# An out-projection of plain f32 products in place of three rounded ones, in an attention and tree-FFN kernel

## What was changed

The tiles wo_hi, wo_lo, at_hi and at_lo go. ScalarE copies ps_o once, into the plain f32 tile at_f, and TensorE multiplies it by wo_f, the f32 weights as they were loaded: two products a quad where there were six. VectorE's at_lo goes, and so do the rounding (ScalarE) and the split (VectorE) of the weights in slot 0. The semaphore at_kept, which ScalarE counts up, stands where at_rounded and at_split stood. (Left out below: the declarations of the semaphores.)

```diff
@@ -81,8 +81,6 @@
         rw_lo = sb("rw_lo", [DM, LEAVES], f32r)
-        wo_hi = sb("wo_hi", [P, PAIRS, DM], f32r)
-        wo_lo = sb("wo_lo", [P, PAIRS, DM], f32r)
         lw = sb("lw", [P, LC, DM])
...
@@ -117,8 +115,7 @@
         pt_sb = [sb(f"pt_sb{i}", [P, 2, BLOCKS]) for i in range(TBUF)]
-        at_hi = [sb(f"at_hi{i}", [P, 2, SEQ], f32r) for i in range(2)]
-        at_lo = [sb(f"at_lo{i}", [P, 2, SEQ], f32r) for i in range(2)]
+        at_f = [sb(f"at_f{i}", [P, 2, SEQ]) for i in range(2)]
 
...
@@ -359,7 +353,7 @@
 
-                wait(pe, at_split, q, turn, LOOP)
+                wait(pe, at_kept, q, turn, LOOP)
                 for j in range(2):
...
@@ -373,18 +367,15 @@
 
             def project_out(q, turn):
                 b, n, i = q // QUADS, 2 * (q % QUADS), q % 2
-                wait(pe, at_rounded, q + 1, turn, LOOP)
-                wait(pe, at_split, q + 1, turn, LOOP)
+                wait(pe, at_kept, q + 1, turn, LOOP)
                 if q == 0:
-                    pe.wait_ge(wo_split, 1)
+                    pe.wait_ge(loaded_out, 3 * 16)
                 if n == 0:
 
                     wait(pe, out_made, b, turn, 2)
-                for k, (w, at) in enumerate(((wo_hi, at_hi), (wo_lo, at_hi), (wo_hi, at_lo))):
-                    for j in range(2):
-                        last = nc.tensor.matmul(ps_w[:, 0:SEQ], w[:, n + j, :], at[i][:, j, :],
-                                                start=(n + j == 0 and k == 0), stop=(n + j == PAIRS - 1 and k == 2),
-                                                skip_group_check=True)
+                for j in range(2):
+                    last = nc.tensor.matmul(ps_w[:, 0:SEQ], wo_f[:, n + j, :], at_f[i][:, j, :],
+                                            start=(n + j == 0), stop=(n + j == PAIRS - 1), skip_group_check=True)
                 last.then_inc(wo_done, 1)
 
             def transpose_out(b, turn):
...
@@ -511,8 +502,7 @@
                 V.tensor_copy(lw_hi[:], lw[:]).then_inc(lw_rounded, 1)
                 split_weights(lw_hi[:], lw_lo[:], lw[:], lw_rounded, lw_split)
 
-            def split_out_weights():
-                split_weights(wo_hi[:], wo_lo[:], wo_f[:], wo_rounded, wo_split)
+            def make_out_bias():
                 dve.wait_ge(loaded_out, 3 * 16)
                 V.tensor_tensor(out_bias[:], bo_b[:], wb_b[:], ALU.add).then_inc(out_bias_made, 1)
 
...
@@ -577,14 +567,6 @@
                     wait(dve, pv_done, QUADS * (b - 1), turn, LOOP)
                 V.tensor_tensor(v_sb[b % 2][:, t, c * VH:(c + 1) * VH], ps_x[:], bv_b[:, c * VH:(c + 1) * VH],
                                 ALU.add).then_inc(v_kept, 1)
-
-            def split_attended(q, turn):
-                i = q % 2
-                wait(dve, at_rounded, q + 1, turn, LOOP)
-                wait(dve, wo_done, q - 1, turn, LOOP)
-                V.tensor_tensor(at_lo[i][:].rearrange("p j q -> p (j q)"), ps_o[:],
-                                at_hi[i][:].bitcast(f32).rearrange("p j q -> p (j q)"), ALU.subtract)\
-                    .then_inc(at_split, 1)
 
             def split_leaves(b, turn):
                 wait(dve, leaft_rounded, b + 1, turn, 2)
...
@@ -612,8 +594,6 @@
                     finish(b - 2, turn)
-                if is_quad(q - V_LAG):
-                    split_attended(q - V_LAG, turn)
                 if is_quad(q - T_LAG):
...
@@ -632,7 +612,7 @@
                 if q == 0:
-                    split_out_weights()
+                    make_out_bias()
 
...
@@ -673,10 +653,6 @@
                 A.activation(lw[:].rearrange("p c m -> p (c m)"), ps_o[:, 0:LC * DM], ACT.Copy,
                              scale=float(0.5 ** DEPTH)).then_inc(lw_kept, 1)
 
-            def round_out_weights():
-                act.wait_ge(loaded_out, 3 * 16)
-                A.activation(wo_hi[:], wo_f[:], ACT.Copy).then_inc(wo_rounded, 1)
-
             def keep_transposed(p, turn):
                 wait(act, pt_done[1], p + 1, turn, PLOOP)
                 wait(act, pv_done, (p - TBUF) // 2 + 1, turn, LOOP)
...
@@ -703,11 +679,11 @@
                 A.activation(qk[i][:, 1, :], ps_t[:, SEQ:2 * SEQ], ACT.Identity, bias=bkt[:, n:n + 1])\
                     .then_inc(qk_kept, 1)
 
-            def round_attended(q, turn):
+            def keep_attended(q, turn):
                 wait(act, pv_done, q + 1, turn, LOOP)
                 wait(act, wo_done, q - 1, turn, LOOP)
-                A.activation(at_hi[q % 2][:].rearrange("p j q -> p (j q)"), ps_o[:], ACT.Copy)\
-                    .then_inc(at_rounded, 1)
+                A.activation(at_f[q % 2][:].rearrange("p j q -> p (j q)"), ps_o[:], ACT.Copy)\
+                    .then_inc(at_kept, 1)
 
             def keep_sum(b, turn):
                 wait(act, wo_done, QUADS * (b + 1), turn, LOOP)
...
@@ -736,7 +712,7 @@
                 if is_quad(q - V_LAG):
-                    round_attended(q - V_LAG, turn)
+                    keep_attended(q - V_LAG, turn)
                 if is_quad(q):
...
@@ -752,7 +728,6 @@
                     keep_lw()
-                    round_out_weights()
 
             round_projection_weights(0)
             round_projection_weights(1)
```

More of the change, by code:

```diff
@@ L148, in attention_and_tree_ffn @@
         wv_split = sem("wv_split")
-        wo_rounded = sem("wo_rounded")
-        wo_split = sem("wo_split")
         lw_made = sem("lw_made")
@@ L194, in attention_and_tree_ffn @@
         pv_done = sem("pv_done")
-        at_rounded = sem("at_rounded")
-        at_split = sem("at_split")
+        at_kept = sem("at_kept")
         wo_done = sem("wo_done")
```

## The program it belongs to

```python
xn = _layernorm(x, axis=-1)                                   # x: (32, 256, 128) f32
# attention
Q = jnp.einsum('hmd,bsm->bshd', W_Q, xn) + b_Q                # K, V alike
QK = jnp.einsum('bqhd,bkhd->bhqk', Q, K)                      # causal: -inf above the diagonal
soft = jax.nn.softmax(QK_masked / math.sqrt(D_HEAD), axis=-1)
attn = jnp.einsum('bhqk,bkhd->bqhd', soft, V)
multi_head = attn.reshape(attn.shape[0], attn.shape[1], NUM_HEADS * D_HEAD)
attended = jnp.einsum('em,bqe->bqm', W_O, multi_head) + b_O   # the out-projection
# tree
gate = jax.nn.sigmoid((xn @ Wq.T) @ routers.T)                # 255 nodes
ret = _leaf_probs(gate) @ leaf_values                         # 256 leaves
x = x + attended + ret @ Wout_w.T + Wout_b
```

## Baseline

| | before |
|---|---|
| time, median of 3 (lowest to highest) | 1007.82 us (1007.49 to 1008.42) |
| the profiled execution | 1008.84 us, its span 1007.0 us |
| granted TensorE clock, mean | 0.996 |
| TensorE products (PE) | busy 986.9 us, 98% |
| TensorE weight loads (PEld) | busy 843.4 us, 84% |
| ScalarE (ACT) | busy 876.7 us, 87% |
| VectorE (DVE) | busy 732.6 us, 73% |
| GpSimd (POOL) | busy 624.1 us, 62% |
| chain that ended last | PE 96%, ACT 1%, DMA 1%, DVE 1%, issue 1% |
| PE's waits for other engines | 16.4 us in all; the load of wkt 8.2 us, ACT qk (L703) 5.3 us |
| PE products of the out-projection, L385 | six of 128x256 a quad, 279 to 283 ns each as recorded |
| ACT at_hi, L709 | 128 of 592 ns |
| DVE at_lo, L585 | 128 of 687 ns |

### One profiled run, no edit

How to read it: one execution, slowest core, us unless ns; L and a number is a source line. 1 busy time by engine, 2 the same in 40 slices (tenths; PEclk the granted TensorE clock), 3 DMA queues, 4 the chain that set the end, 5 groups by cost and what they waited for, 6 DMA issues and landing times.

```text
span 1007.0 us, 35421 instructions
## 1 busy us (share of the span) xinstructions
PE 986.9 (98%) x11030; PEld 843.4 (84%) x11030; DVE 732.6 (73%) x3149; ACT 876.7 (87%) x3049; POOL 624.1 (62%) x909
## 2 busy tenths in 40 slices
PE   5899999999999999999999999999999999999998
PEld 4688888888888888888888888888888888888886
DVE  4777777777777777767777777877777777777764
ACT  4889889889888989888998898998888888899895
POOL 1666566656666656666666666665666565666563
PEclk9999999999999999999999999999999999999999
DMA  4000000000000000000000000000000000000000
GB/s 136 7 8 12 12 8 8 8 11 11 9 8 6 11 11 12 6 11 6 11 11 11 7 11 6 11 11 12 6 9 8 11 11 11 7 6 11 7 7 12
DMA packets 23505, 12.49 MB, mean 12 GB/s; under 512 B 4592, under 2 KB 22768, under 8 KB 23408
## 3 DMA queue, kind: packets, MB, share of 16 engines
q1 hardware_dynamic: 23408, 11.55, 4.8%
HBM read 7.35 MB, written 4.19 MB: 11 GB/s over the span
## 4 chain that ended last, share of the span: by engine, by line
PE 96%; ACT 1%; DMA 1%; DVE 1%; issue 1%; SPq 1%; DVEq 0%; ACTq 0%
PE ps_o L367 19%; PE ps_s L335 16%; PE ps_s L322 16%; PE ps_w L385 9%; PE ps_t L281 8%; PE ps_t L283 6%; PE ps_t L282 6%; PE ps_x L281 4%; PE ps_x L283 4%; PE ps_x L282 4%; PE ps_w L421 2%; PE ps_x L411 1%; PE ps_w L393 1%; DMA bv_b<-in_bv 1%; PE ps_x L429 1%
## 5 line engine op out<-in xcount | busy, mean ns | idle before, releaser
L798 POOL TENSOR_TENSOR p_sb<-p_sb,inv 128x256 f32<-128x256 f32 (+1 forms) x512 | 413.6, 829 | 295.3 <-DVE inv L527 295.3
L691 ACT ACTIVATE p_sb<-p_sb,low 128x128 f32<-128x128 f32 (+1 forms) x1024 | 457.2, 453 | 66.7 <-DVE low L536 66.2
L536 DVE CUSTOM_DVE_ANT_0 p_sb<-ps_s,mask 128x128 f32<-128x128 f32 (+1 forms) x1024 | 301.9, 351 | 131.8 <-PE ps_s L322 126.8
L691 ACT ACTIVATION_READ_ACCUMULATOR p_sb<-p_sb,low 128x1 f32 x1024 | 201.2, 196 | 0.0
L367 PE MATMUL ps_o<-pt_sb,v_sb 128*64 128x256 f32 (+1 forms) x2048 | 194.7, 332 | 0.2 <-DVE pt_sb L522 0.2
L367 PEld LDWEIGHTS ps_o<-pt_sb,v_sb 128*64 128x64 f32 x2048 | 126.8, 136 | 75.4 <-issue 37.9
L335 PE MATMUL ps_s<-ident,p_sb 128*128 128x128 f32 x1536 | 188.9, 273 | 0.2 <-DVE low L536 0.2
L322 PE MATMUL ps_s<-qk 64*64 64x128 f32 (+3 forms) x4096 | 171.7, 304 | 1.1 <-ACT qk L703 1.0
L335 PEld LDWEIGHTS ps_s<-ident,p_sb 128*128 128x128 f32 x1536 | 170.8, 140 | 0.9 <-issue 0.7
L281 PE MATMUL ps_t<-xt_hi,wqk_hi 128*128 128x256 f32 x512 | 158.7, 310 | 5.3 <-ACT qk L703 5.3
L283 PE MATMUL ps_t<-xt_hi,wqk_lo 128*128 128x256 f32 x512 | 144.9, 283 | 0.0
(11 more groups left out here) (85 smaller groups left out, 1383.4 us busy)
## 6 DMA issues: line engine op xcount, KB each, us to landing
xin<-in_x SPq DMA_DIRECT2D x64, 64.0 KB, 2.3
out<-res SPq DMA_DIRECT2D x64, 64.0 KB, 2.1
wqt<-in_wq_t SPq DMA_DIRECT2D x2, 256.0 KB, 3.3
wkt<-in_wk_t SPq DMA_DIRECT2D x2, 256.0 KB, 4.6
wv_f<-in_wv SPq DMA_DIRECT2D x1, 512.0 KB, 6.7
bv_b<-in_bv SPq DMA_DIRECT2D x1, 512.0 KB, 8.2
wo_f<-in_wo SPq DMA_DIRECT2D x1, 512.0 KB, 4.0
lvt<-in_leaf_values_t SPq DMA_DIRECT2D x1, 128.0 KB, 2.8
```

What stands on the lines that cost most here:

```text
L536: last = V.tensor_tensor_reduce(p_sb[p % PBUF][:, h, lo:hi], ps_s[p % 2][h][:, lo:hi], mask[:, lo:hi], 1.0, MASKED, ALU.add, ALU.min, low[ ...
L691: last = A.activation(p_sb[p % PBUF][:, h, lo:hi], p_sb[p % PBUF][:, h, lo:hi], ACT.Exp, bias=low[p % LBUF][:, h, t:t + 1], scale=-1.0, ac ...
L798: last = G.tensor_tensor(s[:, :, lo:hi], s[:, :, lo:hi], r[:, :, t:t + 1].to_broadcast([P, 2, hi - lo]), ALU.mult)
```

## Expected

TensorE was taken to set the time. To 1007.8 us the forecast added 19 for the f32 products and took off 2.5 (2 weight preparation, 0.5 end): 1024 us, 8 times in 10 between 1017 and 1032.

## Timing with the edit

Slower: a run takes 1.4% more time than it did.

The changed kernel takes 1021.78 us (median of 4, 1021.48 to 1022.21) against 1007.88 us of the kernel before in the same comparison: ratio 1.0138, 95% interval 1.012 to 1.0155, 13.9 us slower. The forecast was 1024 us, between 1017 and 1032.

A forecast was written before the change was run, and what follows sets the result against it.

The forecast's parts named there:

- TensorE is the limit, and its stream is paid in full: Steady state: TensorE, busy 986.9 of 1007.0 us, sets the time, so any change to its stream is paid in full.
- An f32 instruction costs twice a rounded one, and a product is two of them: Out-projection: four instructions of 0.213 to 0.22 us replace 0.71 us a quad, 18 to 21 us more over 128 quads.
- The strongest way to the other side: Out-projection: f32 streams columns as fast as rounded, saving 0.24 us a quad, ending near 975 us; faster given 0.06.
- The preparation of the weights leaves the start: 2 us: Start: one-off rounding and split of weights goes, 1.23 us of it on VectorE before the second quad's masking; 2 us off.
- VectorE's subtraction is off the path: 0 us: Each quad: the 0.69 us that VectorE loses is off the path, so nothing was counted for it.
- The shorter chain at the end: 0.5 us: Kernel end: a shorter chain after the change, 0.5 us taken off.

## Review

### Why the prediction was right, and which of its terms were off

The main cause of the 13.9 us that the change costs is TensorE's own stream. Two plain f32 products run as four instructions that hold the stream for 0.86 us a quad; the six rounded ones held it for 0.71. With six rounded products put into the otherwise unchanged new kernel it took 1002.56 us instead of 1021.78: 19.2 us, 0.150 us for each of 128 quads. The change loses these 19.2 us and gives 5.3 of them back elsewhere.

- **TensorE is the limit, and its stream is paid in full.** Right. The chain that ended last is 97% PE after the change, and 0.150 us a quad in the time is 0.15 us a quad in the timeline. It also holds the other way: with half the columns in each f32 product the four instructions took 0.44 us, and the kernel 970.01 us, 51.8 us less.
- **An f32 instruction costs twice a rounded one, and a product is two of them.** Right. This was read from a single call at the start of the kernel, at half the pace of the steady state, and from f32 transposes, which are one instruction each and not products; that both carry over was assumed, and it came true: 0.213 to 0.22 us forecast, 0.215 measured. In terms of the sum, 19 us forecast and 19.2 measured.
- **The strongest way to the other side,** an f32 instruction that streams as fast as a rounded one at the full clock (975 us), did not happen: four such instructions would have shown as 0.47 us a quad, and they took 0.86.
- **The preparation of the weights leaves the start: 2 us.** The rounding and split of the weights, once in slot 0, held up the masks and with them TensorE. The mechanism was right and the term too small: it is about 3.7 us, where the forecast took 2 us without working them out. Between the last product ahead of TensorE's wait and the first attend (the product of the probabilities with the values) lie 14.44 us in the kernel before (42.88 - 28.44) and 10.69 in the changed one (38.52 - 27.83). Of the 3.75 us, 2.24 are the shorter wait (1.14 instead of 3.38 us); 1.5 are the clock: before, TensorE was granted about half of it behind the long wait, and the products from there to the next slot's first projection took 4.37 us (32.21 to 36.58) against 2.88 (29.36 to 32.24). The forecast had the wait and left out the clock. With the preparation alone put back the kernel took 1025.94 us, 4.2 us more (3.5 in that stretch of its trace), with a wait of 3.38 us and a granted clock of 0.50 behind it. The Trainium skill ("TensorE: Matmul & The Clock Gate", section "Part 1: The HAM clock gate") says that the clock is gated to one of two rates by how busy the array has been; the trace agrees, with 0.54 behind 3.38 us of idling in the kernel before and 1.00 behind 1.14 us in the changed one.
- **VectorE's subtraction is off the path: 0 us.** Nearly, but not quite. With the subtraction of the attended values (0.69 us a quad) alone put back the kernel took 1023.21 us, 1.4 us more, and a row of the batch 31.07 us instead of 31.03. The kernel before shows the same beside the one that has six rounded products and no subtraction: 30.47 us a row and 30.43. In both kernels that have it TensorE's weight loads wait 14 times, 3.1 to 3.3 us in all, for ScalarE to keep the projected queries and keys; in the kernels without it that wait is gone. How the subtraction brings it about was not shown.
- **The shorter chain at the end: 0.5 us.** About 0.3 us in the traces. From the end of the out-projection ahead of it to the last attend TensorE's stream had 0.42 us before (997.29 + 0.71 to 998.42) and 0.10 us after (1010.57 + 0.86 to 1011.53).

The traced spans differ by 1020.3 - 1007.0 = 13.3 us. The products are +19.2. The start until the first attend is -4.4: the 3.75 above, and 0.6 ahead of it, where the start varies from run to run. That leaves -1.5, and the two small terms fit it: 0.04 us a row for VectorE's subtraction is 1.3 us, and the end is 0.3. The forecast was 2.2 us too high because it put all that the change gives back at 2.5 us, where it came to 19.2 - 13.9 = 5.3: the preparation was sized too small, and VectorE's subtraction was put at nothing. The two smallest terms are no larger than the uncertainty of the measured times, and rest on the traces.

### What to carry to other kernels

Where TensorE is the limit, price a product by its instructions, each at what its type costs for those columns. Here an f32 product of 128x256 is two instructions of 0.215 us, 0.43 us of the stream, and a split into three rounded ones is 3 x 0.118 = 0.354 us. So the split was the cheaper of the two by 0.075 us a product, and the VectorE work that it needs cost only about 0.01 us a quad. A one-off preparation that stands in an engine's list between two steps of the starting pipeline costs more than its own length: 1.07 us on ScalarE and 1.23 us on VectorE cost 3.5 to 4.2 us, since TensorE waited longer and then ran behind the wait at half its clock.

### What was not expected of the hardware

- The start pays twice: 12 products of 256 columns behind a wait of 3.38 us follow each other in 0.21 us, at a granted clock of 0.50 to 0.54; behind a wait of 1.14 us in 0.12 us, at 1.00. The distance from start to start is the surer sign: in the kernel before, rounded products follow each other in 0.21 us at 13.45 us too, though the profile gives the clock between 12.0 and 14.5 us as 1.00.
- An f32 product has no visible fixed cost beside its columns: 0.110 us an instruction for 128 columns, 0.215 for 256, with weight loads of 0.19 us that overlap fully. The rounded one takes 0.118 us for 256 columns, 0.01 more than half of an f32 instruction.
- With the kernel 98% busy on TensorE, an engine at 73% was still felt there: 0.69 us a quad of VectorE work was worth 0.01 us a quad (31.07 - 31.03 us over the four quads of a row).
